# Four transposed scores of a slot, each on a quarter of the array's rows, and jobs of a shared bank in other slots

**Trace summary.** One profiled execution on the slowest core, in us unless ns is written; L12 is line 12 of the kernel. 1 busy time (PEld: TensorE's weight loads), 2 busy tenths in 40 slices (PEclk: granted clock), 3 DMA queues, 4 the chain that ended last, 5 costly groups with the idle time before them and its releaser, 6 DMA issues.

```text
span 379.8 us, 7410 instructions
## 1 busy us (share of the span) xinstructions
PE 325.0 (86%) x2476; PEld 170.3 (45%) x2476; DVE 260.3 (69%) x665; ACT 227.1 (60%) x293; POOL 162.0 (43%) x203
## 2 busy tenths in 40 slices
PE   6767889999989989998998899999989999999700
PEld 2502323323323333333433232323579999999700
DVE  5496779687788788787789988694448544449204
ACT  1406657989757775746777467578836646555300
POOL 4992535311059006309002705004642777774650
PEclk9966999999999999999999999999999999999965
DMA  4989201100010101000110160000243877788114
GB/s 129 334 224 208 40 0 30 28 2 0 0 30 21 36 0 36 22 1 2 28 29 7 51 215 10 3 2 28 79 144 115 255 247 245 235 253 304 51 52 155
DMA packets 32839, 34.67 MB, mean 91 GB/s; under 512 B 3098, under 2 KB 23618, under 8 KB 32804
## 3 DMA queue, kind: packets, MB, share of 16 engines
q1 hardware_dynamic: 30308, 29.06, 26.5%
q0 software_dynamic: 2496, 5.15, 4.2%
HBM read 10.69 MB, written 9.25 MB: 53 GB/s over the span
## 4 chain that ended last, share of the span: by engine, by line
PE 60%; DVE 26%; issue 4%; ACT 4%; DMA 2%; POOL 2%; POOLq 0%; DVEq 0%; SPq 0%; ACTq 0%
DVE q_aug L860 15%; PE AV L1260 13%; PE SM L1211 11%; PE ST L1332 10%; PE ST L1246 8%; PE ST L1314 3%; PE ST L1315 2%; PE ST L1316 2%; DVE q_aug L867 2%; DVE stats L814 2%; PE MISC L1268 2%; ACT qT L661 1%; PE MISC L1233 1%; DVE x L1022 1%; ACT probs L769 1%
## 5 line engine op out<-in xcount | busy, mean ns | idle before, releaser
L860 DVE TENSOR_REDUCE q_aug<-SM 128x1 f16<-128x512 f32 x240 | 153.5, 688 | 41.6 <-PE SM L1211 40.5
L769 ACT ACTIVATE probs<-ST 128x1024 f32<-128x1024 f32 x128 | 126.1, 1022 | 51.1 <-PE ST L1246 50.8
L1211 PE MATMUL SM<-kTm,qT 128*128 128x512 f16 x240 | 84.4, 389 | 14.0 <-DVE q_aug L860 8.7
L1246 PE MATMUL ST<-qT,kTm 128*128 128x512 f16 x256 | 76.4, 384 | 5.0 <-ACT qT L661 4.9
L558 POOL DMA_INDIRECT xs<-x2s,pos x32 | 31.7, 991 | 88.4 <-DVE pos L973 79.8
L1260 PE MATMUL AV<-probs,v_aug 128*32 128x512 f32 x512 | 68.2, 605 | 0.2 <-ACT probs L769 0.2
L1211 PEld LDWEIGHTS SM<-kTm,qT 128*128 128x128 f16 x240 | 19.9, 97 | 95.0 <-DVE q_aug L860 87.7
L1012 DVE TENSOR_TENSOR w<-ST,wblk 128x512 f32<-128x512 f32 x46 | 31.7, 691 | 37.9 <-PE ST L1316 36.7
L568 POOL DMA_INDIRECT yt<-w,dest x46 | 44.7, 972 | 20.3 <-issue 12.8
L1332 PE MATMUL ST<-w 128*128 x368 | 50.9, 282 | 0.0
L685 ACT ACTIVATE w<-w 128x512 f32<-128x512 f32 x46 | 29.0, 630 | 36.3 <-DVE w L1012 35.1
(11 more groups left out here) (172 smaller groups left out, 368.6 us busy)
## 6 DMA issues: line engine op xcount, KB each, us to landing
wblk<-wpk SPq DMA_DIRECT2D x46, 258.0 KB, 2.7
xg<-xs SPq DMA_DIRECT2D x10, 260.0 KB, 3.2
xs<-xg SPq DMA_DIRECT2D x4, 520.0 KB, 8.2
w<-L_ffn_W SPq DMA_DIRECT2D x1, 2048.0 KB, 11.2
kTm<-kT SPq DMA_DIRECT2D x32, 64.0 KB, 2.0
probs<-yt SPq DMA_DIRECT2D x4, 512.0 KB, 4.8
xt<-L_attn_x SPq DMA_DIRECT2D x4, 256.0 KB, 6.3
out<-x SPq DMA_DIRECT2D x4, 256.0 KB
```

The source lines that it names most:

```text
L769: act.activation(probs[:, n % 4, :, :], ST[:, n % 2, :, :], ACT.Exp, scale=SCALE).then_inc(exp_done, 1)
L860: dve.tensor_reduce(q_aug[:, b % 2, m % 4, m // 4, 24:25], SM[m % 2][:, :], AX.X, ALU.max, negate=True).then_inc(sm_max, 1)
L1211: pe.matmul(SM[m % 2][:, :], qT0[:, b % 2, h // 4, P * (m % 4):P * (m % 4) + P], kTm[:, b % 2, h // 4, h % 4, :], start=True, stop=True).t ...
L1246: mm = pe.matmul(ST[:, n % 2, k % 2, :], kTm[:, b % 2, g, k, P * c:P * c + P], qT1[:, g % 2, :], start=True, stop=True)
```

**Old kernel.**

| | us |
|---|---|
| median of 3 runs (lowest, highest) | 381.75 (381.08, 383.67) |
| the profiled execution, time | 381.7 |
| the profiled execution, span | 379.8 |
| TensorE matmul busy | 325.0 (86%), granted clock 0.96 |
| VectorE busy | 260.3 (69%) |
| ScalarE busy | 227.1 (60%) |
| GpSimd busy | 162.0 (43%) |

**Reference program.**

```python
q = (ln(x) @ Wq + bq)      # 16 heads of 8; k likewise
attn = softmax(einsum('bhnd,bhmd->bhnm', q, k) * C ** -0.5)
x = x + einsum('bhnm,bhmd->bhnd', attn, k)
gate = softmax(ln(x) @ w_gate.T)          # two best of 8 experts, the rest 0
h = gelu(einsum('td,edh->teh', ln(x), W1) + b1)
x = x + einsum('ted,te->td', einsum('teh,ehd->ted', h, W2) + b2, cw)
```

**Modification.** The contraction of a transposed score is cut from 128 rows, of which 96 are zeros, to the head's own 32 rows, so the four scores of a slot lie on four different quarters of the array's rows. They are issued back to back after the slot's second row score instead of in two pairs around it. Jobs of MISC move to other slots, the first job of a slot is filled before the values and the second one behind them, and the copy of "x2" goes to another tile for the first three batch rows, so that "out" jobs can stand between it and "lg". VectorE's and GpSimd's orders follow.

```diff
-        x2f = att[:, :, :].rearrange("p t c -> p (t c)")
+        x2f = [xgT[:, 0, ...].bitcast(F32)] * (B - 1) + [att[:, :, :].rearrange("p t c -> p (t c)")]
...
         IN_SLOT = {
-            0: {2: ("x", 1), 3: ("pr", 1, 0), 4: ("pr", 1, 1), 6: ("k", 1, 0), 7: ("out", 0, 0), 8: ("k", 1, 1),
-                9: ("q", 1, 0), 10: ("q", 1, 1), 11: ("out", 0, 1), 14: ("out", 0, 2)},
+            0: {2: ("x", 1), 4: ("pr", 1, 0), 5: ("pr", 1, 1), 6: ("out", 0, 0), 8: ("k", 1, 0), 9: ("q", 1, 0),
+                10: ("out", 0, 1), 12: ("k", 1, 1), 13: ("q", 1, 1), 14: ("out", 0, 2)},
         }
         for b in range(1, B):
-            IN_SLOT[b] = {2: ("out", b - 1, 3), 5: ("x2", b - 1), 7: ("lg", b - 1), 10: ("rk", b - 1), 12: ("out", b, 0),
-                          13: ("out", b, 1), 14: ("out", b, 2)}
+            IN_SLOT[b] = {2: ("out", b - 1, 3), 5: ("x2", b - 1), 6: ("out", b, 0), 7: ("lg", b - 1), 10: ("out", b, 1),
+                          11: ("rk", b - 1), 14: ("out", b, 2)}
             if b < B - 1:
-                IN_SLOT[b].update({0: ("x", b + 1), 1: ("pr", b + 1, 0), 3: ("pr", b + 1, 1), 6: ("k", b + 1, 0),
-                                   8: ("k", b + 1, 1), 9: ("q", b + 1, 0), 11: ("q", b + 1, 1)})
+                IN_SLOT[b].update({0: ("x", b + 1), 1: ("pr", b + 1, 0), 4: ("pr", b + 1, 1), 8: ("k", b + 1, 0),
+                                   9: ("q", b + 1, 0), 12: ("k", b + 1, 1), 13: ("q", b + 1, 1)})
...
                 for k in (2 * pr, 2 * pr + 1):
-                    mm = pe.matmul(ST[:, n % 2, k % 2, :], kTm[:, b % 2, g, k, P * c:P * c + P], qT1[:, g % 2, :],
+                    rows_h = slice(32 * k, 32 * k + 32)
+                    mm = pe.matmul(ST[:, n % 2, k % 2, :], kTm[rows_h, b % 2, g, k, P * c:P * c + P], qT1[rows_h, g % 2, :],
                                    start=True, stop=True)
...
-                    for bb, m in sm[0:1]:
+                    for bb, m in sm[0:2]:
                         score_max(bb, m)
                     if s < 4 * G:
                         score_pair(b, s, 0)
-                    for bb, m in sm[1:2]:
-                        score_max(bb, m)
-                    if s < 4 * G:
                         score_pair(b, s, 1)
                     for bb, m in sm[2:3]:
                         score_max(bb, m)
-                    for job in misc_of_slot(b, s):
-                        if job[0] != "qr":
-                            fill_misc(job)
+                    for job in misc_of_slot(b, s)[0:1]:
+                        fill_misc(job)
                     if s >= 1 or b >= 1:
                         values(4 * G * b + s - 1)
-                    if qr_of_slot(b, s) is not None:
-                        fill_misc(qr_of_slot(b, s))
+                    for job in misc_of_slot(b, s)[1:2]:
+                        fill_misc(job)
```

More of the change, by code:

```diff
@@ L142, in preln_attention_moe @@
         xgT = sb("xgT", [P, 2, 4, 2, P], F16)
+        x2f = [xgT[:, 0, :, :, :].rearrange("p j a n -> p (j a n)").bitcast(F32)] * (B - 1) + [att[:, :, :].rearrange("p t c -> p (t c)")]
         grid_i = xgT[:, :, :, :, :].rearrange("p q j a n -> p (q j a n)").bitcast(I32)
@@ L583, in _ @@
             inv_sqrt(2, 0)
+            add_out(0, 0)
             ln_apply(2, 0)
-            add_out(0, 0)
             for i in range(3, 6):
@@ L604, in _ @@
                     ln_apply(3, 0)
+                for g in range(2):
+                    add_out(b, g)
                 scatter_all(b - 1)
-                for g in range(3):
-                    add_out(b, g)
+                add_out(b, 2)
             add_out(3, 3)
@@ L703, in take_x2 @@
                 act.wait_ge(misc_full, misc_no["x2", b] + 1)
-                act.activation(x2f[:, :], MISC[:, :], ACT.Copy).then_inc(misc_free, 1)
+                act.activation(x2f[b], MISC[:, :], ACT.Copy).then_inc(misc_free, 1)
             def take_logits(b):
@@ L1065, in between @@
                     choose(b - 1)
-                if (s, k) == (11, 0):
+                if (s, k) == (12, 0):
                     count_new(b - 1)
-                if (s, k) == (11, 1):
+                if (s, k) == (12, 1):
                     add_up()
-                if (s, k) == (11, 2):
+                if (s, k) == (12, 2):
                     open_blocks(b - 1)
-                if (s, k) == (11, 3):
+                if (s, k) == (12, 3):
                     place_experts(b - 1)
-                if (s, k) == (12, 1):
+                if (s, k) == (13, 1):
                     place(b - 1)
@@ L1290, in logits @@
                 for t in range(T):
-                    last = pe.matmul(MISC[:, E * t:E * t + E], x2f[:, P * t:P * t + P], cols[:, :], start=True, stop=True)
+                    last = pe.matmul(MISC[:, E * t:E * t + E], x2f[b][:, P * t:P * t + P], cols[:, :], start=True, stop=True)
                 return last
```

**Effect.** The edit cost 2.2% of the run time.

The kernel takes 391.61 us (390.26 to 392.07) where it took 381.62 us in the same session: ratio 1.022, interval 1.0177 to 1.0263 (the medians alone give 1.026). It became slower by 10 us, on the side that the prediction gave one chance in four, and outside its range.

A forecast was written before the change was run, and what follows sets the result against it. No engine alone was taken to set the attention slot of some 3.4 us; maxima and matmuls tie. Slots without a stall keep their length, stalls of 6.1 us leave 381.75, giving 375.5 us, range 362 to 387.

The forecast's parts named there:

- the side that the prediction gave one chance in four: Whole kernel: slower by over 1%, chance 0.25; faster by over 1% had 0.52, within 1% 0.23.
- 6.1 us in all: Stalls where the third kind of query transpose is filled: new slots and later scores were to cover them, saving 6.1 us.
- Faster scores would let VectorE keep the same pace: Attention slot: four maxima take 2.52 us and matmuls tie with them, so shortening transposed scores buys little.
- I expect the same of quarters of the rows: Second gap, about 0.44 us: four scores of 0.21 us each overlap and fit, as value matmuls on column quarters do.
- The way to a slower kernel that the prediction named, no overlap: If row quarters do not overlap, scores take 0.85 us in a 0.44 us gap; kernel about 402 us.
- Its price of a slot: Without overlap of the row quarters, 0.41 us more in each of 64 slots, 26 us.
- The three waits of 3.5, 1.9 and 0.7 us: TensorE: scores on the third query transpose's copy, transpose on the projection's bias add, and on another query transpose's copy.

**Why the prediction was wrong.**

The prediction was 375.5 us (381.75 less 6.1 is 375.65), as three stalls of 6.1 us in all were to leave the path; measured were 391.61 us against 381.62. Two steps failed: a lower clock had no term in the sum, and the 6.1 us did not come.

**The main cause, which the prediction did not have: TensorE's clock.** It took the clock of before for granted. In the changed kernel the granted clock falls to 0.5, the 1.2 GHz level, in four more places than before, and stays there 10 us longer at the start of attention. Adding two full-row matmuls to each slot, whose output is thrown away, and leaving all else as changed brought the time from 391.6 to 384.0 us, 7.6 of the 10 us lost (by the ratios to the kernel before, 2.2% became 0.7%); in its profile the clock was full from 36 us to the end of attention. The traces of the kernels with and without the added matmuls differ by 9.20 us over attention, of which 9.16 lie in four stretches that hold the falls: four slots at the start (4.80 us), the two slots behind a 2.6 us stall at 127 us (2.58), two at 216 us (1.21), and the last six (0.57). Without the quarter rows they do not come: with full rows in the same schedule the clock stayed at 1.00 from 36 to 245 us, against 0.94, in the traces, although TensorE waited 34 us for maxima there too (39 in the changed kernel). And quarter rows alone, put into the kernel before, cost 0.9% (385.8 us): one of its executions kept the full clock throughout attention and took 381.5 us, another had it at 0.5 until 46 us and again near 206 and 282 us and took 388.4, with equal slots in between. The moved jobs have a hand in it too: in all three traces with quarter rows and the new jobs, and no added matmuls, the clock falls at 127 to 129 us, behind a stall of 2.3 to 2.6 us that the new jobs made; with quarter rows and the old jobs TensorE waits 1.2 us at most, and neither trace has a fall there. With the scores in their old two pairs, but quarter rows and new jobs, the kernel still took 389.6 us. How the loss divides between quarter rows and moved jobs is open, since the new jobs were not run with full rows in the old order.

The Trainium skill says in "TensorE: Matmul & The Clock Gate", Part 1, that the clock is throttled by default and that activity of TensorE releases it. The runs agree: work added to TensorE gave time back.

**"Faster scores would let VectorE keep the same pace" held.** A maximum follows a row score and lets the next one go; the scores stood beside this, and 0.65 us lie between the starts of the second and the third row score with either form. In the execution with quarter rows alone and a full clock, attention from the first values to the last took 230.6 us, against 231.3 before: 0.7 us less for 64 slots, though each pair of scores had shrunk from 0.43 to 0.32 us:

```profile
131.18 0.39 PE SM L1211
131.57 0.32 PE ST L1247 x2
```

**"I expect the same of quarters of the rows" held.** Four scores follow each other in 0.33 us and overlap. The way to a slower kernel that the prediction named, no overlap, did not occur. Its price of a slot is borne out by the run with full rows at the new place, where slots without a stall grew from 3.58 to 4.01 us, 0.43 against the 0.41 reckoned. That this kernel took 401.1 us, close to the 402 reckoned for no overlap, is luck: all 64 slots were to grow, 26 us, and 6 us to be saved, but at a full clock attention grew by 16.3 us only (250.45 against the 234.15 with the added matmuls), as slots with a stall grew less, and the 6 us were not saved. The Trainium skill, "TensorEngine Tiling (Array Packing)", Tiling Modes, says that tiles run in parallel and that a change of the tiling mode drains the engine; the trace agrees: four scores take 0.33 us, and the first begins 0.32 us behind the start of the row score ahead of it, 0.22 us with full rows. Here the 0.1 us costs nothing: the third row score still starts 0.65 us behind the second.

**"6.1 us in all" was wrong too.** The three waits of 3.5, 1.9 and 0.7 us are gone from the list. But with the clock full again, in the kernel with two added matmuls in each slot, attention takes 234.15 us from the first values to the last, 2.9 us more than before. The waits were replaced: 1.3 us of TensorE's waits on the copy of the ranks, which now shares a slot with a query transpose; and one slot is 1.40 us longer. There a VectorE subtraction of normally 0.17 us takes 1.52 us: it ends when a GpSimd operation on the experts' bias ends. Before, the same pair overlapped for 0.62 us only, so 0.90 us are from this. The other 0.5 us are two VectorE operations of an "out" job (L880, L882), which the change put ahead of the same slot's maxima. The timelines of VectorE and GpSimd, after:

```profile
123.75 2.11 POOL L538 TENSOR_TENSOR b2p<-wblk 1x1024 f16<-1x1024 f32 x1 [0.17 <-POOL v_aug L514]
...
124.38 1.52 DVE L822 TENSOR_SCALAR minus<-mv 128x4 f32<-128x4 f32 x1
...
125.88 0.24 DVE L880 RECIPROCAL rden<-MISC 128x16 f32<-128x16 f32 x1
126.16 0.29 DVE L882 TENSOR_TENSOR att<-MISC,rden 128x128 f32<-128x128 f32 x1
```

and before:

```profile
118.89 2.12 POOL L538 TENSOR_TENSOR b2p<-wblk 1x1024 f16<-1x1024 f32 x1 [0.17 <-POOL v_aug L514]
...
120.42 0.62 DVE L821 TENSOR_SCALAR minus<-mv 128x4 f32<-128x4 f32 x1
```

This is the stall behind which the clock falls at 127 us; with the added matmuls the stall remained and the fall did not come. How the rest of the 2.9 us divides among the moved jobs was not isolated. Nor was the share of the new order by itself: the 389.6 us with the scores in two pairs again are not clearly less than the change.

**What to carry to other kernels.**

Where TensorE is not what sets the pace, making its matmuls smaller bought no time here, and took the clock away from all the others; look at the granted clock by stretch before and after, and test with matmuls thrown away into the gap. A wait read from a list is worth its time only if nothing else ends at the same moment: here 6.1 us of waits went and other engines' waits took their place. When jobs move, ask what else runs on the neighbouring engines at the new moment.

**What the runs showed of the hardware.**

The kernel before with quarter rows alone differed by 6.9 us between two executions (381.5 and 388.4 us); 5.4 of them had come by the end of the last of three stretches at a granted clock of 0.5. In the changed kernel's stretch at 0.5 near 130 us the eight value matmuls took 1.94 us instead of 1.07 and a row score 0.61 instead of 0.39.

A VectorE subtraction of 128 x 4 elements began under a GpSimd operation and ended with it in both traces: at 125.90 us against 125.86 after the change, at 121.04 against 121.01 before. The Trainium skill, "SBUF — State Buffer", in the section on its two separate sides, says that VectorE and GpSimd share a pair of ports which one of them holds for a whole instruction; these two pairs of times agree with it.
